# Graph attention on one core: the first weights loaded and split by column parts, two weight splits moved to ScalarE and GpSimd, part of a projection moved forward

## The edit

The keys' and queries' weights are loaded and split in two parts, columns 0 to 127 and 128 to 383, the first parts ahead of everything else; each weight has a buffer of its own, so the loads of the value and output weights wait for nothing. The high parts of the value and output weights are written by ScalarE behind the first two copies, the low parts by GpSimd. In group 0 the first two passes of the next group's first key and query projections (twelve matmuls) stand in the first half of step 2, and only the third pass stays in the second half.

```diff
--- before.py
+++ after.py
@@ -40,7 +40,7 @@
         def sem(name):
             return ctx.enter_context(nc.semaphore(name))
 
-        w_raw = sb("w_raw", [P, 2, NC, HID])
+        w_raw = {w: sb(f"w{w}_raw", [P, NC, HID]) for w in "qkvo"}
         w_hi = {w: sb(f"w{w}_hi", [P, NC, HID], F32R) for w in "qkvo"}
         w_lo = {w: sb(f"w{w}_lo", [P, NC, HID], F32R) for w in "qkvo"}
         bv_rows = sb("bv_rows", [P, HID])
@@ -87,11 +87,13 @@
         V_BANK = (1, 2, 0, 1)
         OUT_BANK = (2, 0, 1, 2)
 
-        w_loaded = [sem(f"w_loaded_{w}") for w in "kqvo"]
+
+        w_first_loaded = {w: sem(f"w{w}_first_loaded") for w in "qk"}
+        w_loaded = {w: sem(f"w{w}_loaded") for w in "qkvo"}
         rows_loaded = sem("rows_loaded")
-        w_split_hi = sem("w_split_hi")
-        w_split_lo = sem("w_split_lo")
-        wq_hi_done = sem("wq_hi_done")
+        w_hi_done = {w: sem(f"w{w}_hi_done") for w in "qkvo"}
+        w_lo_done = {w: sem(f"w{w}_lo_done") for w in "qkvo"}
+        W_PARTS = (slice(0, P), slice(P, HID))
         consts_ready = sem("consts_ready")
         ident_zeroed = sem("ident_zeroed")
         xT_loaded = sem("xT_loaded")
@@ -165,18 +167,22 @@
                 sp.dma_start(x_rows[:], x[bass.ds(g * GB, GB)].rearrange("b n d -> n b d")).then_inc(x_loaded, 16)
 
             w_dram = {"k": wkT, "q": wqT, "v": wvT, "o": woT}
-            for i, w in enumerate("kq"):
-                sp.dma_start(w_raw[:, i], w_dram[w].rearrange("(c p) n -> p c n", p=P)).then_inc(w_loaded[i], 16)
-                if i == 0:
-                    for kc in range(NC):
-                        sp.dma_start(xT_raw[:, kc], xT[0:1, :, kc].rearrange("o p n -> (o p) n")) \
-                            .then_inc(xT_chunk_loaded[kc], 16)
+
+            def load_weight(w, cols, done):
+                sp.dma_start(w_raw[w][:, :, cols], w_dram[w].rearrange("(c p) n -> p c n", p=P)[:, :, cols]) \
+                    .then_inc(done, 16)
+
+            load_weight("k", W_PARTS[0], w_first_loaded["k"])
+            for kc in range(NC):
+                sp.dma_start(xT_raw[:, kc], xT[0:1, :, kc].rearrange("o p n -> (o p) n")).then_inc(xT_chunk_loaded[kc], 16)
+            load_weight("q", W_PARTS[0], w_first_loaded["q"])
             load_adj(0)
+            load_weight("k", W_PARTS[1], w_loaded["k"])
+            load_weight("q", W_PARTS[1], w_loaded["q"])
+            load_weight("v", slice(0, HID), w_loaded["v"])
             sp.dma_start(bv_rows[:], bv.partition_broadcast(P)).then_inc(rows_loaded, 16)
             sp.dma_start(bo_rows[:], bo.partition_broadcast(P)).then_inc(rows_loaded, 16)
-            for i, w in ((2, "v"), (3, "o")):
-                sp.wait_ge(w_split_lo, i - 1)
-                sp.dma_start(w_raw[:, i % 2], w_dram[w].rearrange("(c p) n -> p c n", p=P)).then_inc(w_loaded[i], 16)
+            load_weight("o", slice(0, HID), w_loaded["o"])
 
             def store(g):
                 sp.wait_ge(normed, at(g, GB, GB - 1))
@@ -220,6 +226,10 @@
             pool.wait_ge(adj_loaded, 16)
             for b in range(GB):
                 negate_adj(0, b)
+            for w in "vo":
+                pool.wait_ge(w_hi_done[w], 1)
+                nc.gpsimd.tensor_tensor(w_lo[w][:], w_raw[w][:], w_hi[w][:].bitcast(F32), ALU.subtract) \
+                    .then_inc(w_lo_done[w], 1)
             pool.wait_ge(rows_loaded, 32)
 
             def add_bo(g, b):
@@ -265,8 +275,13 @@
 
         @block.scalar
         def _(act):
-            act.wait_ge(w_loaded[1], 16)
-            nc.scalar.mul(w_hi["q"][:], w_raw[:, 1], -SCALE).then_inc(wq_hi_done, 1)
+            for cols, loaded in zip(W_PARTS, (w_first_loaded["q"], w_loaded["q"])):
+                act.wait_ge(loaded, 16)
+                nc.scalar.mul(w_hi["q"][:, :, cols], w_raw["q"][:, :, cols], -SCALE).then_inc(w_hi_done["q"], 1)
+
+            def round_weight(w):
+                act.wait_ge(w_loaded[w], 16)
+                nc.scalar.copy(w_hi[w][:], w_raw[w][:]).then_inc(w_hi_done[w], 1)
 
             def exp_unit(g, u, prev):
                 r = u % E_RING
@@ -303,6 +318,8 @@
                 if not cur and nxt:
                     copy_qk(0, 0)
                     copy_qk(0, 1)
+                    round_weight("v")
+                    round_weight("o")
                 for s in range(STEPS):
                     w = chunk_of(g, s - 2, prev, cur)
                     if w and s < 2:
@@ -339,28 +356,36 @@
                 dve.wait_ge(xT_chunk_loaded[kc], 16)
                 nc.vector.tensor_copy(xT_hi[:, kc], xT_raw[:, kc]).then_inc(xT_hi_done, 1)
 
-            def split_weight(i):
-                w, raw = "kqvo"[i], w_raw[:, i % 2]
-                if w == "q":
-                    dve.wait_ge(wq_hi_done, 1)
-                    nc.vector.scalar_tensor_tensor(out=w_lo[w][:], in0=raw, scalar=-SCALE, in1=w_hi[w][:].bitcast(F32),
-                                                   op0=ALU.mult, op1=ALU.subtract).then_inc(w_split_lo, 1)
-                    return
-                dve.wait_ge(w_loaded[i], 16)
-                nc.vector.tensor_copy(w_hi[w][:], raw).then_inc(w_split_hi, 1)
-                dve.wait_ge(w_split_hi, {"k": 1, "v": 2, "o": 3}[w])
-                if w == "k":
-                    first_xT_hi(0)
-                nc.vector.tensor_tensor(w_lo[w][:], raw, w_hi[w][:].bitcast(F32), ALU.subtract).then_inc(w_split_lo, 1)
-
-            split_weight(0)
+            def high_keys_weight(n):
+                dve.wait_ge((w_first_loaded, w_loaded)[n]["k"], 16)
+                nc.vector.tensor_copy(w_hi["k"][:, :, W_PARTS[n]], w_raw["k"][:, :, W_PARTS[n]]).then_inc(w_hi_done["k"], 1)
+
+            def low_keys_weight(n):
+                cols = W_PARTS[n]
+                dve.wait_ge(w_hi_done["k"], n + 1)
+                nc.vector.tensor_tensor(w_lo["k"][:, :, cols], w_raw["k"][:, :, cols], w_hi["k"][:, :, cols].bitcast(F32),
+                                        ALU.subtract).then_inc(w_lo_done["k"], 1)
+
+            def low_queries_weight(n):
+                cols = W_PARTS[n]
+                dve.wait_ge(w_hi_done["q"], n + 1)
+                nc.vector.scalar_tensor_tensor(out=w_lo["q"][:, :, cols], in0=w_raw["q"][:, :, cols], scalar=-SCALE,
+                                               in1=w_hi["q"][:, :, cols].bitcast(F32), op0=ALU.mult,
+                                               op1=ALU.subtract).then_inc(w_lo_done["q"], 1)
+
+            high_keys_weight(0)
+            first_xT_hi(0)
+            low_keys_weight(0)
             for kc in range(1, NC):
                 first_xT_hi(kc)
             for kc in range(NC):
                 dve.wait_ge(xT_hi_done, kc + 1)
                 nc.vector.tensor_tensor(xT_lo[:, kc], xT_raw[:, kc], xT_hi[:, kc].bitcast(F32),
                                         ALU.subtract).then_inc(xT_lo_done, 1)
-            split_weight(1)
+            low_queries_weight(0)
+            high_keys_weight(1)
+            low_keys_weight(1)
+            low_queries_weight(1)
 
             def logits_waits(g, s):
                 dve.wait_ge(scores_done, at(g, STEPS, s))
@@ -423,7 +448,7 @@
                 nc.vector.bn_stats(stats[:, b], y[:, b]).then_inc(stats_done, 1)
 
             def mean_and_variance(g, b):
-                dve.wait_ge(w_split_lo, 4)
+                dve.wait_ge(w_lo_done["q"], 2)
                 dve.wait_ge(stats_done, at(g, GB, b))
                 nc.vector.bn_aggr(mean_var[:, b], stats[:, b]).then_inc(mean_done, 1)
 
@@ -451,9 +476,6 @@
                     normalise(g, b)
 
             def body(g, prev2, prev, cur, nxt):
-                if not cur and nxt:
-                    split_weight(2)
-                    split_weight(3)
                 for s in range(STEPS):
                     if cur:
                         logits_waits(g, s)
@@ -524,13 +546,14 @@
                     if i == 0 and n == 2:
                         pe.wait_ge(xT_lo_done, at(g, NC, NC - 1))
                     if very_first and n == 1:
-                        pe.wait_ge(w_split_lo, 1)
+                        pe.wait_ge(w_lo_done["k"], 1)
                     for kc in range(NC):
                         if very_first and n == 0:
                             pe.wait_ge(xT_hi_done, kc + 1)
                         last = pe.matmul(ps_proj[QK_BANK[i]][:], parts[n][0][:, kc, cols], parts[n][1][:, kc],
                                          start=(n == 0 and kc == 0), stop=(n == 2 and kc == NC - 1))
-                last.then_inc(qk_product, 1)
+                if 2 in passes:
+                    last.then_inc(qk_product, 1)
 
             def project_v(g, b):
                 nodes = slice(b * N, (b + 1) * N)
@@ -589,12 +612,16 @@
 
                 if s == 0:
                     pe.wait_ge(qk_copied, at(g, 2 * NC, 0))
+                    if not prev:
+                        pe.wait_ge(w_lo_done["k"], 2)
                     project_qk(g, 2)
```

(23 more changed lines are left out.)

## What the kernel has to compute

```python
q = (x @ Wq.T).reshape(B, N, 12, 32)
k = (x @ Wk.T).reshape(B, N, 12, 32)
v = (x @ Wv.T + bv).reshape(B, N, 12, 32)
a = einsum('bnhd,bmhd->bhnm', q, k) * 384 ** -0.5 + adj[:, None]
a = where(all(a == 0, axis=-1)[..., None], -inf, a)
a = nan_to_num(softmax(a, axis=-1))
o = einsum('bhnm,bmhd->bnhd', a, v).reshape(B, N, 384)
y = x + o @ Wo.T + bo
out = (y - mean(y)) / sqrt(var(y) + 1e-5)
```

## Where the time went without the edit

| | before |
| --- | --- |
| time, median of 3 runs | 651.85 us (651.08 to 652.98) |
| profiled execution | 652.67 us, span 650.6 us |
| busy PE / DVE / ACT / POOL | 608.5 / 530.8 / 470.9 / 366.3 us |
| chain that ended last | PE 80%, ACT 7%, DVE 7%, issue 4%, DMA 2% |
| GpSimd, subtraction of 128x512 (L244) | 1294 ns each |
| DMA moved | 44.97 MB, mean 69 GB/s |

### Its profile

One profiled execution on the slowest core, in us unless ns is written; L12 is line 12 of the kernel. 1 busy time (PEld: TensorE's weight loads), 2 busy tenths in 40 slices (PEclk: granted clock), 3 DMA queues, 4 the chain that ended last, 5 costly groups with the idle time before them and its releaser, 6 DMA issues.

```text
span 650.6 us, 19007 instructions
## 1 busy us (share of the span) xinstructions
PE 608.5 (94%) x5856; PEld 530.3 (82%) x5856; DVE 530.8 (82%) x2555; ACT 470.9 (72%) x1874; POOL 366.3 (56%) x390
## 2 busy tenths in 40 slices
PE   5969999999999999999999999999999999999982
PEld 3757889889888887988888788988978888898882
DVE  5865798878978887897888879788897988789786
ACT  2768688777877877688687858877786787768770
POOL 2265473664737467473755747366574746647342
PEclk9969999999999999999999999999999999999997
DMA  7210031220313113031310403121031311301112
GB/s 267 81 49 18 3 114 51 79 83 0 113 48 113 48 32 129 0 113 48 113 48 3 147 11 113 48 97 64 0 113 48 113 48 41 120 0 50 49 50 97
DMA packets 29862, 44.97 MB, mean 69 GB/s; under 512 B 1168, under 2 KB 27536, under 8 KB 29840
## 3 DMA queue, kind: packets, MB, share of 16 engines
q1 hardware_dynamic: 29840, 44.70, 19.9%
HBM read 32.11 MB, written 12.58 MB: 69 GB/s over the span
## 4 chain that ended last, share of the span: by engine, by line
PE 80%; ACT 7%; DVE 7%; issue 4%; DMA 2%; POOL 0%; ACTq 0%; POOLq 0%; DVEq 0%
PE ps_proj L531 30%; PE ps_proj L540 12%; PE ps_proj L550 11%; PE ps_scores L572 10%; PE ps_scores L563 8%; PE ps_oT L584 7%; ACT probs L277 3%; ACT probs_T L293 3%; DVE neg_logits L373 1%; DVE v L405 1%; DMA w_raw<-in_wvT 1%; DVE y L435 1%; DVE abs_max L381 1%; DMA w_raw<-in_wkT 1%; DMA out<-y 1%
## 5 line engine op out<-in xcount | busy, mean ns | idle before, releaser
L277 ACT ACTIVATE probs<-neg_logits,neg_max 128x128 f32<-128x128 f32 x768 | 299.9, 402 | 133.7 <-DVE neg_max L373 133.7
L233 POOL TENSOR_TENSOR probs<-probs,row_scale 128x512 f32<-128x512 f32 x192 | 202.1, 1053 | 263.2 <-DVE row_scale L391 260.2
L373 DVE CUSTOM_DVE_ANT_0 neg_logits<-ps_scores,neg_adj 128x128 f32<-128x128 f32 x768 | 165.5, 286 | 2.2 <-PE ps_scores L563 2.1
L277 ACT ACTIVATION_READ_ACCUMULATOR probs<-neg_logits,neg_max 128x1 f32 x768 | 152.7, 199 | 0.0
L381 DVE TENSOR_REDUCE abs_max<-neg_logits 128x4 f32<-128x512 f32 x192 | 130.3, 678 | 0.0
L293 ACT COPY probs_T<-ps_scores 128x512 f32<-128x512 f32 x192 | 98.7, 599 | 10.5 <-PE ps_scores L572 10.4
L572 PE MATMUL ps_scores<-ident,probs 128*128 128x128 f32 x768 | 94.6, 277 | 5.4 <-DVE neg_max L373 3.6
L572 PEld LDWEIGHTS ps_scores<-ident,probs 128*128 128x128 f32 x768 | 86.9, 143 | 13.7 <-issue 6.9
L387 DVE RECIPROCAL inv_sum<-exp_sum 128x4 f32<-128x4 f32 x192 | 32.7, 170 | 43.8 <-ACT probs L277 43.4
L550 PE MATMUL ps_proj<-wo_hi,oT_hi 128*128 128x384 f32 x189 | 65.6, 347 | 2.8 <-DVE oT_lo L396 2.8
L584 PE MATMUL ps_oT<-probs_T,v 128*32 128x128 f32 x1536 | 52.0, 276 | 14.6 <-DVE v L405 13.2
(11 more groups left out here) (59 smaller groups left out, 1026.0 us busy)
## 6 DMA issues: line engine op xcount, KB each, us to landing
x_rows<-in_x SPq DMA_DIRECT2D x16, 768.0 KB, 4.5
xT_raw<-in_xT SPq DMA_DIRECT2D x15, 768.0 KB, 5.5
out<-y SPq DMA_DIRECT2D x15, 768.0 KB, 3.6
adj_raw<-in_adj SPq DMA_DIRECT2D x16, 256.0 KB, 3.6
xT_raw<-in_xT SPq DMA_DIRECT2D x3, 256.0 KB, 4.3
out<-y SPq DMA_DIRECT2D x2, 384.0 KB, 2.5
w_raw<-in_wkT SPq DMA_DIRECT2D x1, 576.0 KB, 4.0
w_raw<-in_wqT SPq DMA_DIRECT2D x1, 576.0 KB, 6.4
```

The lines of the kernel that those rows point to most:

```text
L233: nc.gpsimd.tensor_tensor(e, e, row_scale[:, u % E_RING].unsqueeze(2).to_broadcast([P, HC, N]), ALU.mult).then_inc(probs_scaled, 1)
L277: last = nc.scalar.activation(probs[:, r, h], neg_logits[:, u % A_RING, h], ACT.Exp, scale=-1.0, bias=neg_max[:, r, h:h + 1], accum_out=ex ...
L373: last = nc.vector.tensor_tensor_reduce(out=neg_logits[:, u % A_RING, h], in0=ps_scores[h][:, b * N:(b + 1) * N], in1=neg_adj[:, b], scale ...
```

## On the chip

The kernel needs nearly the same time, 0.26% less.

The changed kernel takes 650.83 us (median of 19 runs, 648.55 to 652.79) against 652.8 us before (19 runs, 651.08 to 654.21). The ratio is 0.9974, 95% interval 0.9962 to 0.9986, so 0.9 to 2.5 us faster. The forecast was 648.2 us with a range up to 650.3; the median lies 0.5 us above the range. The forecast counted its saving of 3.7 us from 651.85 us, a median of three launches; the median of 19 launches is 1.0 us higher, and the saving from there is 2.0 us. The profiled execution took 652.65 us (span 650.2, mean clock 0.987), at the slow edge of its 19; other spans go down to 646.5 at 0.991.

What follows compares the result with a forecast made beforehand. The prediction took TensorE to bound the kernel nearly throughout. From 651.85 us it subtracted 3.5 us for the head and 0.2 us for the moved products, giving 648.15, said as 648.2 us, range 646.2 to 650.3.

Steps and rivals of the forecast that it cites:

- What bounds the kernel: Whole kernel: TensorE binds nearly throughout, so the change acts only before group 1 and in TensorE's holes there.
- The head, 3.5 us: Loads and splits before group 0: shorter key split, earlier query products, logits and ScalarE key copy; 3.5 us saved.
- GpSimd's two splits, about 2.9 us each, done before its first scaling: In the head: GpSimd splits two weights, about 2.9 us each, ending before its first scaling.
- The hole of 3.59 us before the transposes: TensorE's idle time before the transposes takes twelve next-group products; the clock may return, making the transposes 1.7 us shorter.
- ScalarE binds next, 1.2 us gained: Before group 1's scores: ScalarE's query copy limits next, its copies begin no earlier than 45.6, about 1.2 us gained.
- Over 3 us of idle time and the lower clock behind it, 1 us: Before group 1's scores: TensorE idles over 3 us; the lower clock may follow and cost about 1 us.
- The slower side: ScalarE's rounding waits for output weights, cancelling the head's saving, and new idle brings the lower clock: 652.9 us; slower 0.05.
- The second term: Moved products before group 1: ScalarE's gain of about 1.2 us less about 1 us for the clock, counted 0.2 us.

## Afterwards

### Why the prediction named the right direction and too large a gain

The main cause of the measured outcome: the kernel is faster because its head, the loads and splits before group 0, is shorter. The moved products add nothing on the whole, because the lower TensorE clock behind the idle stretch that they create takes back what they save. With the head changed and the products left where they were, the kernel took 650.52 us (ratio to before 0.9983, interval 0.9971 to 0.9995), against 650.83 and 650.51 us with both parts (0.9974 and 0.9975). With the products moved and the head as before it took 652.13 us (ratio 1.0006, interval 0.9994 to 1.0018). That it is the clock which takes the saving back is shown by ten products with no use, put into that idle stretch of the changed kernel: the clock stayed up and the kernel took 648.65 us, 1.9 us less than with the head alone.

Point by point:

- **What bounds the kernel.** Said: TensorE, so only the stretch before group 1 and TensorE's holes in it count. Held nearly. From group 1's second scores on the changed kernel ran almost as before (12.7 us to the next scores in both). But in the profiled execution its lead shrank on the way, from 1.19 us there to 0.43 at the last group's first scores (592.17 against 592.60 us), by steps of 0.08 us between a group's third scores and the next group's first. In a second trace of the same kernel only 0.10 us was lost so. The cause of these steps is open.
- **The head, 3.5 us.** This is the step that failed, by size. The traces of the changed head give 1.9 to 2.5 us at group 0's second scores (23.37 to 24.01 us against 25.89). By its times the head alone saved 1.8 us (650.52 against 652.32; by the ratio's interval 0.3 to 1.9 us).

  I had put the first query product at 9.2 us and the scores' end at 13.4; in the profiled execution they came at 9.98 and 14.77. The first part of that error is a wait read wrongly: I had said that VectorE sets the pace there. Before the change TensorE waited only 0.38 us for VectorE's split of the queries' weight, and until 11.42 us it was still at its nine key products, which ran 0.43 us apart. In the changed kernel they began 1.5 us earlier, ran 0.43 us apart again, and reached to 9.98 with the split done at 9.21. The second part is that the query products, now earlier, can run slowly too: three of 512 columns took 1.48 us where the same three took 0.97 us before. I had priced them at the speed of the old place. This differs between executions; other traces of the same head have 1.48, 1.12 and 0.86 us.

  A second limit lies within half a microsecond of the first: ScalarE rounds the output weights ahead of its first exponential, and only at 15.5 to 16.3 us, when their load has landed. I had named that wait with a "perhaps" and put it in the sum at next to nothing; the exponentials start at 16.6 to 17.3 us instead of 15.7. In the execution where the query products took 0.86 us, that path held the head: TensorE waited 0.95 us for ScalarE's key copy, and the second scores came at 23.94. With TensorE kept busy from 1.5 us on the first scores came 0.5 us earlier, and ScalarE's key copy held TensorE again. With the output weights taken off that path TensorE's start held it. Removing either alone brought the second scores no further than 23.70 and 24.07 us. That both must go together is argued from these rows, not shown.
- **GpSimd's two splits, about 2.9 us each, done before its first scaling.** Held: 2.69 us each, the last done at 20.08 us, and the scaling began at 20.25, released by VectorE.
- **The hole of 3.59 us before the transposes.** Said: the work would bring the clock back and make the transposes 1.7 us shorter. Held: 1.96 us instead of 3.67.
- **ScalarE binds next, 1.2 us gained.** Held. ScalarE's query copy before group 1 starts at 48.81 us instead of 52.67, 3.9 us earlier, of which 2.5 are the head's. Group 1's first scores gained 1.6 us beyond the head in the changed kernel (4.13 less 2.52), 1.9 in its second trace, and 2.6 with the products moved alone.
- **Over 3 us of idle time and the lower clock behind it, 1 us.** The mechanism was right, the price was a guess with too little spread. The idle stretch was 2.5 to 2.8 us. Behind it the same 12.46 us of work took 15.40 us in one trace of the changed kernel, 14.00 in another, and 12.46 with the moved products alone: a price of 2.9, 1.5 or 0 us for the same idle time. On the whole it takes back the gain of 1.6 to 1.9 us: the kernel takes the same time with the products moved as without. Ten products with no use put into that stretch kept the granted clock at 1.00, brought group 1's second scores to 61.50 us and the time to 648.65 us (ratio 0.9949, interval 0.9934 to 0.9965).
- **The slower side.** It needed the output weights to delay ScalarE by all that the head saves. They do delay it, by 0.9 to 1.6 us against the forecast start, which trims the gain and does not undo it.

So the first term of the sum, 3.5 us for the head, was 1.0 to 1.6 us too large by the traces and 1.7 by the times. The second term, 0.2 us, came out by luck: it is the difference of a gain that was larger than I had put it (1.6 to 1.9 us against 1.2) and a price that differs from execution to execution (0 to 2.9 us against 1). The rest of the distance from 648.2 to 650.83 us, 1.0 us, is no error of the mechanism: I had started from a median of three launches that lay 1.0 us below the median of 19. I had given a chance of 0.78 to more than 0.3% and 0.17 to less; the measured 0.26% is of the less likely kind, and its interval reaches over the bound. A range reaching to 651 us would have been justified, had I allowed for first products at half speed and for a price of the clock that differs by 3 us from execution to execution.

The Trainium skill, page "TensorE: Matmul & The Clock Gate", section "Part 1: The HAM clock gate", says of the clock that "the default state is throttled, and activity releases the throttle", and that the monitor does not start afresh with a kernel, so that the number of slow matmuls varies between runs of one kernel. The traces agree: the first products ran 0.43 us apart in every kernel without the added work at the start (0.23 later on), and the first three query products behind them took 1.48, 1.12 or 0.86 us in traces of the same head.

### What to carry to other kernels

Moving TensorE's work forward into a hole is worth only what the engine behind it (here ScalarE) is brought forward. If the work that was moved leaves a new hole, look at the granted clock behind that one, and fill it, if need be with products nobody reads. Price matmuls at a kernel's start from rows at the start, not from the place that they had before. And when a split is handed to another engine, ask which load that engine now waits for ahead of its first urgent work.

### What the runs showed of the hardware

- An idle stretch of TensorE of 2.3 to 2.8 us was followed by the lower clock at one place always and at another only in part. The stretch of 2.34 us before group 0's first values was followed by it in every trace; the one before group 1 was followed by it in three of the four traces that have it idle. The fall came from 0.3 us ahead of the restart to 0.8 us behind it. In the changed kernel the idle time ended at 49.45 us, the recorded clock is 0.65 from 49.0 to 49.5 and 0.50 from 49.5 to 54.0, and the first scores already took 2.09 us. With products added at the start the idle time ended at 49.23 us, and the clock is 1.00 until 50.0 and 0.54 from 50.0 to 50.5.
- In the head the granted clock is recorded as 1.00 while the products run 0.43 us apart, which is their spacing at a recorded 0.50 (1.28 us from one row of three to the next at 52.92 and 54.20 us in the changed kernel). There the spacing of the products tells the speed, and the recorded clock does not.
- With 2.6 us of useless products in an idle stretch the whole kernel went from 650.83 and 650.51 us to 648.65.
- A rounding of 128x1152 float32 took 1.16 us on ScalarE; the subtraction of the same size took 2.69 us on GpSimd and 1.36 us on VectorE.
